# Row maxima that read the projected tile and a copy of k sent block by block; value sums in two banks

**Profiler page.** One profiled execution on the slowest core, in us unless ns is written; L12 is line 12 of the kernel. 1 busy time (PEld: TensorE's weight loads), 2 busy tenths in 40 slices (PEclk: granted clock), 3 DMA queues, 4 the chain that ended last, 5 costly groups with the idle time before them and its releaser, 6 DMA issues.

```text
span 1553.1 us, 41947 instructions
## 1 busy us (share of the span) xinstructions
PE 1450.2 (93%) x16346; PEld 1103.6 (71%) x16346; DVE 1069.5 (69%) x1587; ACT 1084.8 (70%) x1196; POOL 1126.7 (73%) x561
## 2 busy tenths in 40 slices
PE   6798889998999999998999899999999999999988
PEld 2454567777777777777778777777777777777755
DVE  6756968685858676776768585868587777776333
ACT  1244577876777768676867677777778687778964
POOL 2335578786878778786878687868787687878765
PEclk9899999999999999999999999999999999999999
DMA  3001030202020201102020202020201102020000
GB/s 92 1 1 35 22 86 2 71 2 74 2 71 2 54 21 32 42 9 67 2 71 2 74 2 71 2 74 2 54 19 34 41 10 63 2 71 17 2 1 27
DMA packets 25197, 51.61 MB, mean 33 GB/s; under 512 B 6832, under 2 KB 13232, under 8 KB 25008
## 3 DMA queue, kind: packets, MB, share of 16 engines
q1 hardware_dynamic: 22640, 47.56, 11.9%
q10 hardware_dynamic: 2368, 1.32, 0.3%
HBM read 5.67 MB, written 1.05 MB: 4 GB/s over the span
## 4 chain that ended last, share of the span: by engine, by line
PE 73%; DVE 9%; DMA 8%; issue 5%; POOL 3%; SPq 1%; ACT 1%; DVEq 0%; ACTq 0%; POOLq 0%
PE ps L501 17%; PE ps L515 13%; PE ps L516 12%; PE ps L528 7%; PE ps L530 6%; PE ps L532 6%; DMA k<-k 4%; DMA k<-q 3%; POOL p_lo L1050 3%; DVE maxes L912 3%; PE ps L508 2%; PE ps L402 2%; DVE k L901 2%; PE ps L404 1%; PE ps L403 1%
## 5 line engine op out<-in xcount | busy, mean ns | idle before, releaser
L1050 POOL TENSOR_TENSOR p_lo<-p,p_hi 128x1024 f16<-128x1024 f32 x472 | 1008.6, 2143 | 284.3 <-ACT p_hi L723 283.0
L912 DVE TENSOR_REDUCE maxes<-ps 128x1 f32<-128x512 f32 x1024 | 698.8, 690 | 194.8 <-PE ps L501 192.3
L719 ACT ACTIVATE p<-ps 128x1024 f32<-128x1024 f32 x512 | 530.0, 1035 | 305.4 <-PE ps L516 301.5
L723 ACT ACTIVATE p_hi<-ps 128x1024 f16<-128x1024 f32 x512 | 527.5, 1030 | 0.0
L501 PE MATMUL ps<-k,q 128*128 128x512 f32 x1024 | 443.3, 437 | 51.6 <-DMA k<-q 26.6
L528 PEld LDWEIGHTS ps<-v_head,p_hi 128*128 128x128 f16 x4096 | 376.7, 97 | 135.1 <-issue 114.0
L528 PE MATMUL ps<-v_head,p_hi 128*128 128x65 f16 x4096 | 438.6, 195 | 9.4 <-DVE o_sb L953 6.9
L530 PE MATMUL ps<-v_head,p_hi 128*128 128x64 f16 x4096 | 435.0, 196 | 0.0
L532 PE MATMUL ps<-v_head,p_lo 128*128 128x65 f16 x4096 | 432.4, 193 | 0.0
L515 PE MATMUL ps<-q,k 128*128 128x512 f32 x1024 | 427.4, 417 | 2.3 <-ACT p L708 1.9
L516 PE MATMUL ps<-q,k 128*128 128x512 f32 x1024 | 410.3, 401 | 0.0
(11 more groups left out here) (128 smaller groups left out, 946.9 us busy)
## 6 DMA issues: line engine op xcount, KB each, us to landing
q<-k SPq DMA_DIRECT2D x64, 256.0 KB, 3.8
v_head<-v_all SPq DMA_DIRECT2D x16, 516.0 KB, 3.5
k<-k SPq DMA_DIRECT2D x32, 256.0 KB, 4.3
k<-q SPq DMA_DIRECT2D x32, 256.0 KB, 3.0
xT_sb<-in_xT SPq DMA_DIRECT2D x4, 256.0 KB, 6.9
wkq<-in_wkq SPq DMA_DIRECT2D x16, 64.0 KB, 2.3
out_xT<-xT_sb SPq DMA_DIRECT2D x4, 256.0 KB, 2.1
v_all<-in_wgu SPq DMA_DIRECT2D x2, 384.0 KB, 5.7
```

The costliest lines, as they stand in the source:

```text
L719: nc.scalar.activation(p32[:, p % RING, :], src, ACT.Exp, scale=DH ** -0.5)
L723: nc.scalar.activation(p_hi[:, p % RING, :], src, ACT.Exp, scale=DH ** -0.5).then_inc(hi_done, 1)
L912: ins = nc.vector.tensor_reduce(maxes[:, t, kb:kb + 1], src, AX, ALU.max).then_inc(aux_used, 1)
L1050: nc.gpsimd.tensor_tensor(p_lo[:, p % RING, :], p32[:, p % RING, :], p_hi[:, p % RING, :], ALU.subtract).then_inc(lo_pool, 1)
```

**Starting point.**

- time, median of 3 runs: 1544.01 us (1538.46 to 1550.08)
- time of the profiled execution: 1554.92 us
- its span: 1553.1 us
- TensorE matmuls busy: 1450.2 us (93%)
- GpSimd busy: 1126.7 us (73%)
- ScalarE busy: 1084.8 us (70%)
- VectorE busy: 1069.5 us (69%)
- main transfer queue: 47.56 MB, 11.9% of 16 DMA engines' span

**Reference program.**

```python
qkv = x @ W_w.T + W_b
Q, K, V = jnp.split(qkv, 3, axis=-1)
split_heads = lambda t: t.reshape(b, n, H, DH).transpose(0, 2, 1, 3)
q, k, v = map(split_heads, (Q, K, V))
scale = DH ** (-0.5)
dots = jnp.einsum('bhik,bhjk->bhij', q, k) * scale
attn = jax.nn.softmax(dots, axis=-1)
out = jnp.einsum('bhij,bhjk->bhik', attn, v)
out = out.transpose(0, 2, 1, 3).reshape(b, n, H * DH)
return out @ out_w.T + out_b
```

**Change tried.**

- The products for the maxima take the projected tile k1 (k above, q below) as weights and k2 (a row of ones and zeros above, the copy of k below) as data. They then contain q times k plus k's first row, taken at the query's own position, and the shift adds that row back, loaded by a small transfer into the shift tile.
- k2 is sent in four blocks of 512 columns, each behind its projection, with a semaphore of its own; q1 is sent in two halves. The rest of k is put in place of q in k1 only behind the maxima that read that block.
- The four projections of a head go one to a tick instead of two; the maxima begin at tick 3 instead of 5 and are spread evenly up to tick 28.
- The sums of the values of one block of queries go to bank 4 and those of the next to bank 5.
- The weights of the next projection are split on GpSimd at tick 8 instead of on VectorE at tick 31, and VectorE takes the residue at ticks 29 and 31 instead of 2 and 29.

```diff
-MAX_FROM = 5
+MAX_FROM = 3
+MAX_TO = 28
+MAXES = 64
 SIDE = 3
 SHIFT_AT = 29
+SPLIT_AT = 8
 H_RING = 5
 DOWN_BANK = (0, 1, 0, 3)
-LOW_DVE = (2, 29)
+LOW_DVE = (29, 31)
+AUX_BANKS = (6, 7)
...
-    if v < 2:
-        jobs += [("proj", parity, 2 * v), ("proj", parity, 2 * v + 1)]
-    if MAX_FROM <= v < SHIFT_AT:
-        n = sum(SIDE - len(aux_jobs(p - v + u + PAIR, True)) for u in range(MAX_FROM, v))
-        jobs = [("max", parity, k) for k in range(n, min(64, n + SIDE - len(jobs)))] + jobs
+    if v < 4:
+        jobs.append(("proj", parity, v))
...
+def maxes_in(v):
+    n = 0
+    for u in range(MAX_FROM, v + 1):
+        due = -(-MAXES * (u - MAX_FROM + 1) // (MAX_TO - MAX_FROM + 1))
+        n = min(due, MAXES, n + SIDE - max(len(head_jobs(u + i * HEAD, False)) for i in range(2)))
+    return n
+def aux_jobs(p, last):
+    v, parity = p % HEAD, (p // HEAD + 1) % 2
+    jobs = head_jobs(p, last)
+    if last and p >= HEAD:
+        return jobs
+    return [("max", parity, n) for n in range(maxes_in(v - 1), maxes_in(v))] + jobs
...
-    return (n // 2, n % 2) if n < 16 else (8 + (n - 16) // 2, n % 2) if n < 32 else ((n - 32) // 2, 2 + n % 2)
+    four, m = divmod(n, 16)
+    t, kb = (m % 4, m // 4) if four == 0 else (m // 4, m % 4)
+    return 4 * four + t, kb
...
-        o_ps = ps[:, 4, 0:4 * (DH + 1)].rearrange("p (t v) -> p t v", v=DH + 1)
-        def aux_bank(m, first=False):
-            return 4 + m % 4 if first else 6 + m % 2
+        o_ps = [ps[:, 4 + i, 0:4 * (DH + 1)].rearrange("p (t v) -> p t v", v=DH + 1) for i in range(2)]
+        def first_bank(m):
+            return 4 + m % 4
...
-        wkq_ready = sem("wkq_ready")
+        wkq_ready, wkq_half = sem("wkq_ready"), sem("wkq_half")
         v_in = [sem(f"v_in{i}") for i in range(2)]
         wo_in = sem("wo_in")
         kq_split = sem("kq_split")
-        spread_hi = sem("spread_hi")
-        spread_lo = [sem(f"spread_lo{i}") for i in range(2)]
+        k2_in = [sem(f"k2_in{b}") for b in range(NB)]
+        q1_in, k_row_in, k_lo_in = sem("q1_in"), sem("k_row_in"), sem("k_lo_in")
...
+        def aux_bank(p, k, last, first=False):
+            n = sum(len(tick_jobs(q, last, first)) for q in range(0 if first else ROT, p)) + k
+            return AUX_BANKS[n % 2]
...
-            def spread(i, n, half):
-                cols = slice(half * T // 2, (half + 1) * T // 2)
-                sp.wait_ge(kq_split, n * 2 + half + 1)
-                sp.dma_start(f32(q1[i][0:DH, cols]), f32(k1[i][DH:P, cols])).then_inc(spread_hi, 16)
-                sp.dma_start(f32(q1[i][DH:P, cols]), f32(k1[i][DH:P, cols])).then_inc(spread_hi, 16)
-                sp.dma_start(f32(k2[i][DH:P, cols]), f32(k1[i][0:DH, cols])).then_inc(spread_hi, 16)
-                sp.wait_ge(spread_hi, n * 96 + half * 48 + 48)
-                sp.dma_start(f32(k1[i][DH:P, cols]), f32(q2[i][0:DH, cols])).then_inc(spread_lo[half], 16)
+            def spread(i, n):
+                for b in range(NB):
+                    cols = slice(b * BLK, (b + 1) * BLK)
+                    sp.wait_ge(kq_split, n * NB + b + 1)
+                    sp.dma_start(f32(k2[i][DH:P, cols]), f32(k1[i][0:DH, cols])).then_inc(k2_in[b], 16)
+                    if b % 2:
+                        if b == NB - 1 and (not isinstance(n, int) or n):
+                            sp.wait_ge(shift_in, n * 16)
+                        cols = slice((b - 1) * BLK, (b + 1) * BLK)
+                        sp.dma_start(f32(q1[i][0:DH, cols]), f32(k1[i][DH:P, cols])).then_inc(q1_in, 16)
+                        sp.dma_start(f32(q1[i][DH:P, cols]), f32(k1[i][DH:P, cols])).then_inc(q1_in, 16)
+                sp.wait_ge(q1_in, n * 64 + 64)
+                sp.dma_start(f32(shift[:]), f32(k1[i][0:1, :]).rearrange("o (t n) -> o t n", t=NT)).then_inc(k_row_in, 16)
+            def spread_lo(i, n, max_done):
+                for b in range(NB):
+                    cols = slice(b * BLK, (b + 1) * BLK)
+                    sp.wait_ge(aux_done, max_done(b))
+                    sp.dma_start(f32(k1[i][DH:P, cols]), f32(q2[i][0:DH, cols])).then_inc(k_lo_in, 16)
             def place_shift(i, n):
                 sp.wait_ge(shift_ready, n + 1)
-                for half in range(2):
-                    sp.wait_ge(spread_lo[half], n * 16 + 16)
+                sp.wait_ge(k_lo_in, n * 64 + 64)
                 sp.dma_start(f32(q2[i][0:1, :]).rearrange("o (t n) -> o t n", t=NT), f32(shift[:])).then_inc(shift_in, 16)
             load_w(0, 0)
             load_w(1, 1)
-            for half in range(2):
-                spread(0, 0, half)
+            spread(0, 0)
+            spread_lo(0, 0, lambda b: NB + 16 * b + 16)
             place_shift(0, 0)
             sp.wait_ge(v_lo_done, 2 * NT)
             sp.wait_ge(ones_done, 3)
             load_v(0, 0)
             load_v(1, 1)
             load_wo(0)
-            for half in range(2):
-                spread(1, 1, half)
+            spread(1, 1)
             def pair_moves(g, last):
+                def max_done(v0, b):
+                    p = next(p for p in range(v0 + ROT, v0 + HEAD) if maxes_in(p % HEAD) >= 16 * b + 16)
+                    before = aux_before(p, last) + 16 * b + 16 - maxes_in(p % HEAD - 1)
+                    return g * AUX_PAIR + before
                 if not last:
                     load_w(0, g * 2 + 2)
+                spread_lo(1, g * 2 + 1, lambda b: max_done(0, b))
                 place_shift(1, g * 2 + 1)
                 if last:
                     for i in range(2):
                         sp.wait_ge(v_in[i], NP * 16)
                     load_ff()
                     return
-                for half in range(2):
-                    spread(0, g * 2 + 2, half)
                 load_w(1, g * 2 + 3)
+                spread(0, g * 2 + 2)
                 sp.wait_ge(pv_done, g * PAIR + HEAD)
                 load_v(0, g * 2 + 2)
+                spread_lo(0, g * 2 + 2, lambda b: max_done(HEAD, b))
                 place_shift(0, g * 2 + 2)
-                for half in range(2):
-                    spread(1, g * 2 + 3, half)
+                spread(1, g * 2 + 3)
...
                     t, kb = max_operands(job[2])
-                    return pe.matmul(out, q1[i][:, t * P:(t + 1) * P], k1[i][:, cols(kb)], start=True, stop=True)
+                    return pe.matmul(out, k1[i][:, t * P:(t + 1) * P], k2[i][:, cols(kb)], start=True, stop=True)
...
-                        out = o_ps[:, t, :]
+                        out = o_ps[v // 8 % 2][:, t, :]
...
+            def new_block(n):
+                return n // 4 if n < 16 and n % 4 == 0 else None
             def first_max(n):
-                if n == 0:
-                    pe.wait_ge(spread_lo[0], 16)
-                if n == 16:
-                    pe.wait_ge(spread_lo[1], 16)
+                if new_block(n) is not None:
+                    pe.wait_ge(k2_in[new_block(n)], 16)
                 pe.wait_ge(aux_used, NB + n - 3)
-                aux(("max", 0, n), aux_bank(NB + n, True)).then_inc(aux_done, 1)
+                aux(("max", 0, n), first_bank(NB + n)).then_inc(aux_done, 1)
...
-                    for half in range(2):
-                        if job[0] == "max" and job[2] == 16 * half:
-                            pe.wait_ge(spread_lo[half], (n + 1) * 16 + 16)
+                    if job[0] == "max" and new_block(job[2]) is not None:
+                        pe.wait_ge(k2_in[new_block(job[2])], (n + 1) * 16 + 16)
...
-                    after_turn = job[0] == "out" and k == 0 and len(jobs) < 3
-                    pe.wait_ge(aux_used, m if after_turn else m - 1)
-                    aux(job, aux_bank(done + k)).then_inc(aux_done, 1)
+                    back = used_before(p, k, last, first)
+                    if job[0] == "out":
+                        back = min(back, turn_back(p, k, last))
+                    pe.wait_ge(aux_used, m - back)
+                    aux(job, aux_bank(p, k, last, first)).then_inc(aux_done, 1)
...
-                    if q % 8 == 0 and not (first and q == 0):
-                        pe.wait_ge(o_used, g * 8 + q // 8)
+                    if q % 8 == 0 and not (first and q == 0) and not (isinstance(g, int) and g * 8 + q // 8 < 2):
+                        pe.wait_ge(o_used, g * 8 + q // 8 - 1)
...
-                    if b % 2:
-                        nc.vector.scalar_tensor_tensor(q2[i][:, cols(b)], src, bkq[i][:], f32(k1[i][:, cols(b)]),
-                                                       ALU.add, ALU.subtract).then_inc(aux_used, 1)
-                        dve.wait_ge(aux_used, m + 1)
-                        dve.sem_inc(kq_split)
-                    else:
-                        nc.vector.scalar_tensor_tensor(q2[i][:, cols(b)], src, bkq[i][:], f32(k1[i][:, cols(b)]),
-                                                       ALU.add, ALU.subtract).then_inc(aux_used, 1)
```

(83 more changed lines are left out.)

**Effect.** Change in run time: +0.49%.

The changed kernel takes 1550.77 us (1548.59 to 1557.05), the kernel before, on the same chip, 1544.01 us (1534.97 to 1550.94), 13 runs each: a ratio of 1.0049 with a 95% interval of 1.0027 to 1.0071. The change costs about half a per cent.

A forecast was written before the change was run, and what follows sets the result against it. TensorE was taken to bound the loop over heads, with its losses where a head begins. Gains of 72 us there, about 7 for the bank, 5 for the start and 5 for smoother ticks gave 89 us less: 1455 us, range 1425 to 1495.

The forecast's parts named there:

- The maxima no longer wait for the second transfer: At a head's start, the change takes the second transfer, for which TensorE stood 26.6 us, out of the maxima's way.
- The transferred blocks have two or three ticks before their first use, and the sum has no wait for a bank or for VectorE: At a head's start, the maxima need only k2, one 128 KB transfer behind one projected block, two or three ticks ahead.
- 44 us of idle time and 30 us of lost clock in 1000 us lie at the head's start and go with the transfers: Loop over heads, 365 to 1365 us: 44.16 us idle and about 30 us lost to the clock lie where heads begin.
- The step from 74 us in these 1000 us to 80 over the whole loop: Whole loop: 44 + 30 us in 1000 us become about 80, of which nine tenths, 72 us, were taken as gain.
- About 7 us for the second value bank: Value sums: alternating between two banks removes TensorE's 6.9 us wait for the division, a gain of about 7 us.
- 5 us for smoother ticks: Ticks of a head: spreading the maxima over 26 ticks smooths the load, a gain of 5 us.
- 5 us for an earlier start: Start of the kernel: the first head starts earlier, a gain of 5 us.
- The strongest way to the other side, the low part of k and the shift at the end of a head: Before next head's first scores: two transfers of some 3 us; at 6 us in 15 heads, 1545 us or little more.

**Why the prediction was wrong.**

A head takes 32 ticks, and a tick is one block of scores and ScalarE's exponentials of it. Beside the scores TensorE runs side jobs for the next head: four projections, and products whose row maxima VectorE takes. They go into PSUM banks that VectorE has to empty before the next side job can use them. VectorE also divides the sums of the values, and takes the float16 residue of the exponentials for some ticks.

The main cause of the measured outcome: the change took TensorE's wait for the transfers away, and put in its place a wait for VectorE two ticks earlier. The maxima now begin in tick 3, beside the last projection and the division. VectorE needs 3.5 us there in a tick of 2.45 us, and comes to it late behind a residue of 2.93 us. TensorE's side jobs need banks that VectorE empties, there are two, and the scores stand behind the side jobs in TensorE's order. Ticks 2 and 3 went from 3.7 us together to 8.2 to 8.8, where two ticks with three side jobs each take 4.9. With the maxima begun in tick 5, and nothing else altered, the changed kernel took 1523.49 us instead of 1550.77, 1.2% less than the kernel before; with the free bank as a third one for the side jobs it took 1533.38 us; with the residue done one tick earlier 1538.82 us. With the later maxima and the earlier residue together it took 1516.85 us. So the loop lost about what it gained: in the profiled executions it is 5.7 us shorter than before (the one of before lies 7 us further above its median), while the start is 2.4 us later and the end, at a lower clock, 3.5 us longer.

In the kernel before, ticks 2 and 3 had no side jobs (1.8 us each), and VectorE used that time to finish the projections. Its last step on them (q), the residue of tick 2 and the first maxima, at the head's start shown in the profile before (start, duration; in brackets the idle time before, and what ended it):

```profile
367.56 0.75 DVE L903 SCALAR_TENSOR_TENSOR q<-ps,bkq,k 128x512 fp32r<-128x512 f32 x1
...
370.32 1.23 DVE L945 TENSOR_TENSOR p_lo<-p,p_hi 128x1024 f16<-128x1024 f32 x1 [0.51 <-ACT p_hi L723]
...
374.45 1.38 DVE L912 TENSOR_REDUCE maxes<-ps 128x1 f32<-128x512 f32 x2 [1.36 <-PE ps L501]
```

The transfers ran until 370.89 + 2.90 = 373.79 us, beyond all this work, and VectorE stood idle when the first maxima came. So they hid what VectorE had to do.

Step by step, for a forecast of 89 us less (1455 us, with 1425 to 1495 as the range), where 1550.77 us were measured against 1544.01:

- *The maxima no longer wait for the second transfer.* Right: 26.6 us of waiting became 0.3.
- *The transferred blocks have two or three ticks before their first use, and the sum has no wait for a bank or for VectorE.* This is the step that failed. It asked when the data is there, and not when the banks and VectorE are free; the waits for VectorE that came measured 19.0 us ahead of the products and 5.8 us ahead of a projection. Before, the transfers had hidden VectorE's work.
- *44 us of idle time and 30 us of lost clock in 1000 us lie at the head's start and go with the transfers.* Mis-sized. Of the 44 us, 20.2 were the transfer and 4.5 the division; 19.1 stood ahead of the same matmul every second head as "issue", where the body of the loop begins anew, and stayed (18.6 after, 20.4 with the later maxima). The division's wait was counted twice, in the 44 and by itself. Of the clock's 30 us about half did go with the transfers: where TensorE had stood for them, in ticks 4 and 5 of the even heads, the granted clock was 0.66 to 0.80 in five heads of six before and 1.00 in all six after, some 14 us as an estimate from clock and length of these stretches. The rest lay at the loop's turn, in ticks 5 and 6 of the odd heads, at 0.71 to 0.83 in all six heads before; after, it was 0.71 to 0.84 in three of them and 1.00 in three. How much falls there differs between executions, and the profiled one of before was 11 us above its median. The step from 74 us in these 1000 us to 80 over the whole loop has no working: at the same rate the 1286 us of the loop make 95.
- *About 7 us for the second value bank.* The wait for the division is gone from the trace. But with the value sums back in one bank only 1.0 us of it is listed, and the changed kernel took 1554.92 us, 2 to 4 us more, with overlapping intervals. So little of the 6.9 us was the bank's to give there; what else took them away was not tried.
- *5 us for smoother ticks.* A tick takes 2.45 us with three side jobs and 2.2 with two. A product moved to another tick costs its 0.23 us there, so spreading them gains little while TensorE is the bound. With the maxima begun in tick 5 more ticks hold three of them, ticks 7 to 27 grew by 1.1 us a head, and the kernel was 27 us faster all the same.
- *5 us for an earlier start.* The first projection came 10 us later, at 152.59 instead of 142.60 us, behind a new wait for GpSimd's row of ones. The first products for the maxima won most of it back: the first head's first exponential starts at 210.27 instead of 207.87 us.
- *The strongest way to the other side, the low part of k and the shift at the end of a head.* Not what happened: tick 31 fell from 2.4 to 1.8 us, and no wait for those transfers is listed. The time did end near the 1545 us named there, by another road.

Even with VectorE's waits in ticks 2 and 3 gone, the kernel is 23 us faster than before (1516.85 against 1539.93 on that chip), not 89. Of the other 66 us the turn of the loop is the largest part that a trace shows: in that kernel ticks 5 and 6 take 10.4 us in the odd heads and 4.9 in the even ones, 33 us more in six turns. The products moved out of ticks 3 and 4 cost 1.1 us a head in later ticks. How the rest divides was not tried.

**What to carry to other kernels.**

When a wait is removed, ask what ran under it. Here VectorE caught up in the ticks that the transfers kept free of side jobs, and the work moved into those ticks met a VectorE that was not done. Where an engine with in-order work hands results on through two buffers, count the receiver's work tick by tick, not over the span (VectorE was 70% busy overall), and begin the next kind of job only when its queue is empty. A free buffer goes to the hand-over with the longest summed wait at the critical place: in this kernel the free PSUM bank was worth 22 us at the side jobs and 2 to 4 at the value sums.

**What the hardware showed unexpectedly.**

In the changed kernel VectorE's residue, which reads two tiles of SBUF, took 1.22 us while GpSimd was idle and 2.93 us when it began 0.29 us into a GpSimd residue (14 times, 2.92 to 2.94 us). GpSimd's ran to its end at 367.60 + 2.14 = 369.74 us; VectorE's began at 367.89, so 1.85 us of the 2.93 lie under it and 1.08 us behind. The next residue of GpSimd, begun under VectorE's, took 2.83 us instead of 2.14. So the two were served one after the other.

The Trainium skill says the same in "SBUF — State Buffer", section "SBUF: two separate sides": a VectorE instruction with two inputs from SBUF and a GpSimd instruction that reads SBUF use one shared pair of ports; the one that starts first has it for its whole instruction, and the other waits. The trace agrees, with 2.93 us against 1.22.

Such a collision need not cost its length: with the maxima from tick 5 on, the same 2.93 us were there, and moving the residue away brought only 7 us over 15 heads.

Ahead of the first matmul in the loop's body TensorE stood still for some 3 us in every kernel of this study, 18.2 to 20.4 us in six turns. After one such stop of the changed kernel, of 3.32 us, the matmuls followed one another every 0.43 us instead of 0.23, the lower of the clock's two levels (1.2 and 2.4 GHz). In the 5 us behind its six stops the granted clock was 0.50, 0.66 and 0.68 behind three and 1.00 behind the other three; in the kernel before it was 0.50 to 0.70 behind all six. That it is the turn of the loop is read from its place alone.
